# x's halves first on SyncE's queue, W1 behind them without a gate, a table late, and norm to gather half by half

## The chip, the cores and the metric

The kernel runs on all 8 NeuronCores of one Trainium2 chip, one launch, each core working on its own slice of the input with the same weights and without any exchange. Engines of a core: TensorE (PE; its weight loads are listed as PEld), VectorE (DVE), ScalarE (ACT), GpSimd (POOL) and SyncE (SP); 16 DMA engines serve the queues of SyncE (q1) and ScalarE (q10). The metric is the device time of the slowest core in microseconds; a kernel's time is the median of its runs. Two kernels are told apart from about 2% on.

## The reference, cut to what matters

x is (8, 512, 256) in float32, one row of the 8 per core: 512 tokens of 256 numbers.

```python
x = x + 0.5 * ffn(layernorm(x))          # FFN0
x = x + attention(layernorm(x))          # 4 dilated branches, 16 heads of 16, segments of 128
x = x + 0.5 * ffn(layernorm(x))          # FFN1, the same weights

def ffn(x):                              # groups of 32 tokens, 32 experts x 4 sets = 128 choosers
    logits = einsum('bntd,des->bntes', grouped, Wc) + bc + tie
    perm = (logits == max over the 32 tokens of the group)     # each chooser picks one token
    permuted = einsum('bntd,bntes->bnesd', grouped, perm)      # the gather
    inner = relu(einsum('bnesd,esdf->bnesf', permuted, W1) + b1)
    result = einsum('bnesf,esdf->bnesd', inner, W2) + b2
    return einsum('bnesd,bntes->bntd', result, perm)           # back to the tokens
```

W1 and W2 are 128 x 256 x 32 floats each, 4 MB (4.2 million bytes) each; a core reads them once and keeps them.

## The kernel before, in words

A core's 512 tokens lie in 4 tiles of 128 (NT = 4); a half is two tiles, 256 tokens (TH = 2, HT = 256), and 8 groups of 32 tokens. Everything stays in SBUF between the stages: layernorm 0, FFN0, layernorm 1, attention, layernorm 2, FFN1. The program is written out engine by engine: each of the five blocks is the exact order in which that engine issues, and semaphores tie them together. There is no planner.

One FFN runs so. `statistics(ln, h)` (line 323, DVE) makes mean and variance of a half's two tiles; `deviations` (230, ScalarE) takes the root; `normalize` (337, DVE) takes the reciprocal and writes xn. `turn_xn` (494, PE) transposes xn, two 128 x 128 blocks for each tile, into PSUM, `columns` (235, ScalarE) copies a half of them to xT. PE then puts the bias and the tie-break into the logits' bank with a product of two rows (`shift`, line 508, the tile `shift` coming by a DMA of its own) and adds the logits of a half with two matmuls (line 512; in the trace each float32 product of this kind shows as two). DVE reduces the maximum of each group (351) and compares (353): choiceT. PE transposes it (520), ScalarE copies the first half's choice (254), DVE the second's (357), and PE gathers the chosen tokens with 32 matmuls for each half (529). ScalarE and DVE share the evacuation of the 8 gathered banks into PT (259, 362): three of the first half on ScalarE and one on DVE, two and two of the second. All of these lie ahead of the first layer.

The two layers go in four groups of 4 MB / 4 of W1 and of W2: `first_layer(g)` waits for w1's piece g (546), adds 64 trace matmuls (554); DVE adds b1 (367); PE turns the hidden rows (564); ScalarE applies relu (264); `second_layer(g)` (567, 32 trace matmuls of line 575) waits for w2's piece g; DVE turns the result's blocks (374) and then, after all four groups, brings them back to the choosers (379); PE adds them to the tokens (588). The order on PE is first_layer 0 and 1, turn_hidden 0, first_layer 2, second_layer 0, turn_hidden 1, first_layer 3, second_layer 1, turn_hidden 2, [FFN0 alone: wait for s_set 11], second_layer 2, turn_hidden 3, tokens_own 0, second_layer 3.

That wait (601, 602) is for GpSimd's small products from the table `rest` (lines 196 to 205): masked biases for the attention and b2h = 0.5 b2, which `tokens_own` (581) uses.

`keep_warm(bank, n)` (488) issues n products of zeros of 512 columns on PE whose result nobody reads; WARM holds their counts at each place. FILL (721) does 60 small ones at the start.

Queues. SyncE issues x's first half, waits for the table `first` (192 KB: the identity and Wc, line 168), then W1 in four pieces of 1 MB with b1 (0.5 MB) behind the first of them, then W2 in four pieces, and then, each after a group of FFN0's second layer, the four pieces of W_qkv, and W_o and the last biases. ScalarE issues first, shift, x's second half and rest at its start. Each queue hands its transfers over in order.

Weights that arrive in FFN0 are at hand in FFN1.

Of the kernel before, what the change touches and what calls it, by code (L numbers as in the profile page):

```python
# [21 lines left out]
P = 128  # L22
# [4 lines left out]
TOK = 512  # L27
NT = TOK // P
HALVES = 2
TH = NT // HALVES  # L30
HT = TOK // HALVES
# [26 lines left out]
BRANCH_WEIGHT = 1.0 / DIL  # L58


WARM = {"stage": (9, 4, 10), "xn": (0, 5, 5), "xT": 2, "end": 2, "tokens": ((2, 2, 5), (2, 2, 2)), "choice": (2, 2), "chosen": 2}


FILL = 60
# [6 lines left out]
def macaron(nc, ins, out):  # L71
# [13 lines left out]
    shift = nc.alloc_sbuf_tensor("shift", [2, NX + HT], F32)  # L85
    rest = sb("rest", sum(REST.values()))
# [6 lines left out]
    idf = part(first, FIRST, "idf")  # L93
# [6 lines left out]
    x = sb("x", NT, D)  # L100
    xn = sb("xn", NT, D)
    xT = sb("xT", C, TOK)
# [60 lines left out]
    with block:  # L163
        @block.sync
        def _(sp):

            sp.dma_start(x[:, 0:TH], ins["x"][0:HT].rearrange("(t p) d -> p t d", p=P)).then_inc(s_x[0], 16)
            sp.wait_ge(s_first, 16)
            for g in range(NQR):
                sp.dma_start(w1[:, g * OQ:(g + 1) * OQ], ins["w1"][:, g * OQ:(g + 1) * OQ], max_dma_last_dim=PIECE).then_inc(s_w1[g], 16)  # L170
                if g == 0:
                    sp.dma_start(b1[:], ins["b1"], max_dma_last_dim=PIECE).then_inc(s_b1, 16)
            for g in range(NQR):
                sp.dma_start(w2[:, g * QD:(g + 1) * QD], ins["w2"][:, g * QD:(g + 1) * QD], max_dma_last_dim=PIECE).then_inc(s_w2[g], 16)
            for i in range(DIL):
                sp.wait_ge(s_yp, i + 1)
                sp.dma_start(wqkv[:, i], ins["wqkv"][:, i], max_dma_last_dim=PIECE).then_inc(s_wqkv[i], 16)
            sp.dma_start(wo[:], ins["wo"], max_dma_last_dim=PIECE).then_inc(s_wo, 16)

            sp.dma_start(bv[:], ins["bv"], max_dma_last_dim=PIECE).then_inc(s_bv, 16)  # L180
            sp.dma_start(bo[:], ins["bo"]).then_inc(s_bo, 16)

            for t in range(NT):
                sp.wait_ge((s_x_act, s_x_dve)[t % 2], (NT, 0)[t % 2] + t // 2 + 1)
                sp.dma_start(out[t * P:(t + 1) * P], x[:, t]).then_inc(s_out, 16)
            sp.wait_ge(s_out, 16 * NT)
# [35 lines left out]
        def _(act):  # L222
            act.dma_start(first[:], ins["first"]).then_inc(s_first, 16)
            act.dma_start(shift[:], ins["shift"]).then_inc(s_shift, 16)
            act.dma_start(x[:, TH:NT], ins["x"][HT:TOK].rearrange("(t p) d -> p t d", p=P)).then_inc(s_x[1], 16)
            act.dma_start(rest[:], ins["rest"]).then_inc(s_rest, 16)
            act.wait_ge(s_set, 1)
            act.activation(scratch[:], eps[:], ACT.Sqrt)

            def deviations(ln, h):  # L230
                act.wait_ge(s_aggr, NT * ln + (h + 1) * TH)
                act.activation(std[:, h * TH:(h + 1) * TH], mv[:, h * TH:(h + 1) * TH, 1], ACT.Sqrt,
                               bias=eps[:, 0:1]).then_inc(s_std, 1)

            def columns(ln, h):

                act.wait_ge(s_xn_turned, NT * ln + (h + 1) * TH)
                psum = PS[:, h].rearrange("p (c m) -> p c m", c=C)
                if ln == 1:
                    mh = M // HALVES  # L240
                    act.activation(xT[:].rearrange("p c (i m) -> p c i m", i=DIL)[:, :, :, h * mh:(h + 1) * mh],  # L241
                                   psum.rearrange("p c (m i) -> p c i m", i=DIL), ACT.Copy).then_inc(s_xT, 1)
                else:
                    act.activation(xT[:, :, h * HT:(h + 1) * HT], psum, ACT.Copy).then_inc(s_xT, 1)

            def ffn(f):
                ln = 2 * f
                if f == 0:
                    for h in range(HALVES):
                        deviations(ln, h)  # L250
                for h in range(HALVES):
                    columns(ln, h)
                act.wait_ge(s_choice_turned, HALVES * f + 1)
                act.activation(choice[:, 0:TH].rearrange("p t (x o) -> p t x o", x=X2), PS[:, CH[0], 0:HT].rearrange("p (t o x) -> p t x o", t=TH, x=X2), ACT.Copy
                               ).then_inc(s_choice[0], 1)
                for h in range(HALVES):
                    act.wait_ge(s_gat, HALVES * f + h + 1)
                    for g in range(ACT_GROUPS[h]):
                        act.activation(by_group[:, h, :, g], PS[:, h * G + g].rearrange("p (t c x o) -> p t c x o", t=TH, c=C, x=X2),  # L259
                                       ACT.Copy).then_inc(s_PT_act, 1)  # L260

                for g in range(NQR):
                    act.wait_ge(s_ht, NQR * f + g + 1)
                    act.activation(hT[:, g].rearrange("p q w -> p (q w)"), PS[:, HTP[g % 2], 0:QD * P], ACT.Relu, scale=0.5  # L264
                                   ).then_inc(s_hT, 1)
                if f == 1:
                    for t in range(0, NT, 2):
                        act.wait_ge(s_sum, NT + t + 1)
                        act.activation(x[:, t], PS[:, TOKB[t], 0:D], ACT.Copy).then_inc(s_x_act, 1)
# [44 lines left out]
            projected(2)  # L314
            act.activation(scratch[:], eps[:], ACT.Sqrt)
            projected(3)
            deviations(2, 0)
            deviations(2, 1)
            ffn(1)

        @block.vector
        def _(dve):
            def statistics(ln, h):
                tiles = range(h * TH, (h + 1) * TH)
                if ln == 0:
                    dve.wait_ge(s_x[h], 16)
                for t in tiles:
                    if ln == 1:
                        dve.wait_ge(s_x_act, t + 1)
                    elif ln == 2:  # L330
                        dve.wait_ge(s_added, t + 1)
                    dve.bn_stats(st6[:, t], x[:, t]).then_inc(s_stat, 1)  # L332
                for t in tiles:
                    dve.wait_ge(s_stat, NT * ln + t + 1)
                    dve.bn_aggr(mv[:, t], st6[:, t]).then_inc(s_aggr, 1)
# [112 lines left out]

            for h in range(HALVES):
                statistics(0, h)  # L450
            for h in range(HALVES):
                normalize(0, h)
            dve.wait_ge(s_first, 16)
            ffn(0)
# [20 lines left out]
                normalized(i)  # L475
            dve.wait_ge(s_spread, DIL)
            dve.wait_ge(s_xb, NT)
            for h in range(HALVES):
                for t in range(h * TH, (h + 1) * TH):
                    dve.tensor_tensor(x[:, t], PS[:, RES[t], 0:D], x[:, t], ALU.add).then_inc(s_added, 1)  # L480
                statistics(2, h)
            normalize(2, 0)
            normalize(2, 1)
            ffn(1)

        @block.tensor
        def _(pe):
            def keep_warm(bank, products):


                for _ in range(products):
                    pe.matmul(PS[:, bank], idle[:, 0:P], idle[:], start=True, stop=True)  # L492

            def turn_xn(ln, bank):
                for t in range(NT):
                    if t == TH:
                        keep_warm(bank, WARM["xn"][ln])
                    pe.wait_ge(s_xn, NT * ln + t + 1)
                    for c in range(C):
                        at = c * HT + t % TH * P  # L500
                        op = pe.transpose(PS[:, t // TH, at:at + P], xn[:, t, c * P:(c + 1) * P], idf)  # L501
                    op.then_inc(s_xn_turned, 1)

            def ffn(f):
                turn_xn(2 * f, 3)
                pe.wait_ge(s_shift, 16)
                for h in range(HALVES):
                    pe.matmul(PS[:, LG[h], 0:HT], shift[:, 0:NX], shift[:, NX:NX + HT], start=True, stop=False)
                for h in range(HALVES):
                    pe.wait_ge(s_xT, HALVES * 2 * f + h + 1)  # L510
                    for c in range(C):
                        op = pe.matmul(PS[:, LG[h], 0:HT], wc[:, c], xT[:, c, h * HT:(h + 1) * HT],  # L512
                                       start=False, stop=c == C - 1)
                    op.then_inc(s_logit, 1)
# [16 lines left out]
                                               choice[g * GT:(g + 1) * GT, h * TH + t], start=True, stop=True)  # L531
                    op.then_inc(s_gat, 1)

                keep_warm(3, WARM["choice"][0])
                turn_choice(0)
                keep_warm(3, WARM["choice"][1])
                gather(0)
                turn_choice(1)
                gather(1)
                pe.wait_ge(s_PT_act, sum(ACT_GROUPS) * f + ACT_GROUPS[0])  # L540
                keep_warm(0, WARM["chosen"])
# [181 lines left out]
            pe.wait_ge(s_first, 16)  # L723
            ffn(0)
            keep_warm(2, WARM["stage"][1])
            turn_xn(1, 2)
            keep_warm(7, WARM["xT"])
            pe.wait_ge(s_xT, HALVES * 2)
            queries_keys(0)
# [84 lines left out]
```

## Time and profile before

| | us |
|---|---|
| median of 3 runs | 130.9 |
| the three runs | 129.15, 130.9, 131.01 |
| the profiled execution, its own time | 129.31 |
| its span on the slowest core (core 7) | 127.5 |
| spans of the eight cores | 122.5 (core 5) to 127.5 (core 7) |
| busy on core 7: PE, DVE, ACT, POOL | 109.4, 74.6, 32.2, 11.6 |
| bytes moved on core 7 | 15.45 MB, 121 GB/s over the span |

The page and the trace are those of one execution. Times in them count from the first instruction of a core. The span ends with the last instruction; the execution's own time also has what lies around the span. "PEclk" is the granted clock of TensorE in tenths of full speed; its two levels are 1.2 and 2.4 GHz, 5 and full in that row. In the chain of waits each line is one stretch of the work that ended last, in order of time; "issue" is time in which the engine waited for nothing that the profile shows. A row of the timeline ends with the idle time ahead of the instruction and with what released it. Some matmul records are missing, so counts can be short by a few.

### The profile page before, as it was taken

Reading aid. Unit: us, or ns where it says so; the run is one execution under the profiler, and the core shown is the slowest. Engines: PE = TensorE matmul, PEld = TensorE weight load, DVE = VectorE, ACT = ScalarE, POOL = GpSimd, SP = SyncE. Lnnn points to the kernel's source line nnn. Section 1 sums busy time; section 2 is a strip of 40 time slices with the busy share of each in tenths; the row PEclk is TensorE's granted clock in tenths of the full one; section 3 lists DMA queues with packets and bytes.
Section 4 is the critical chain, followed back from the end, with each engine's and each line's share of the span. In section 5 each row is a group of like instructions: output and inputs, shape, how many; then the busy total and the mean of one; then the engine's idle time right before and its main releaser. Section 6 shows DMA issues by size and latency. Waiting matters only on the chain.

```text
span 127.5 us, 3784 instructions; the slowest of 8 cores (122.5 to 127.5 us)
## 1 busy us (share of the span) xinstructions
PE 109.4 (86%) x1716; PEld 70.9 (56%) x1716; DVE 74.6 (59%) x152; ACT 32.2 (25%) x68; POOL 11.6 (9%) x25
## 2 busy tenths in 40 slices
PE   5969987709849989999999999998959969989891
PEld 5336555604516352469988887764427638656520
DVE  0370534203536299817999979674590563399991
ACT  1341044100011003370021555747022181111020
POOL 8061000000000000000033075000000000000000
PEclk9995589975785699999999999999999999999999
DMA  2879999999998869920000000000000000000013
GB/s 50 240 176 321 321 331 316 312 336 320 285 322 222 245 161 226 368 83 3 5 0 0 0 5 5 0 8 0 0 0 0 5 0 5 0 5 5 0 41 123
DMA packets 8467, 15.45 MB, mean 121 GB/s; under 512 B 386, under 2 KB 1796, under 8 KB 8452
## 3 DMA queue, kind: packets, MB, share of 16 engines
q1 hardware_dynamic: 7888, 14.55, 37.7%
q10 hardware_dynamic: 564, 0.67, 2.1%
q8 instruction: 13, 0.21, 0.7%
q14 instruction: 2, 0.02, 0.0%
HBM read 14.70 MB, written 0.52 MB: 119 GB/s over the span
## 4 chain that ended last, share of the span: by engine, by line
PE 70%; DVE 16%; issue 6%; DMA 4%; ACT 2%
PE PS L575 10%; PE PS L554 8%; PE PS L492 6%; PE PS L621 6%; DVE back L379 5%; PE PS L512 4%; PE PS L529 4%; DMA x<-in_x 4%; PE PS L681 4%; PE PS L651 4%; PE PS L696 3%; DVE pool_b L374 3%; PE PS L634 3%; PE PS L564 3%; DVE st L332 3%
## 5 line engine op out<-in xcount | busy, mean ns | idle before, releaser
L374 DVE STREAM_TRANSPOSE pool_b<-PS 128x512 f32<-128x512 f32 x16 | 15.6, 1049 | 9.6 <-PE PS L575 9.6
L492 PE MATMUL PS<-idle 128*128 128x512 bf16 x64 | 19.7, 429 | 0.0
L554 PE MATMUL PS<-w,pool_a 128*32 128x64 f32 x512 | 10.4, 238 | 5.6 <-issue 3.8
L575 PE MATMUL PS<-w,hT 64*32 64x256 f32 x256 | 12.7, 479 | 2.7 <-issue 2.2
L554 PEld LDWEIGHTS PS<-w,pool_a 128*32 128x32 f32 x512 | 9.3, 146 | 7.5 <-issue 4.7
L420 DVE TENSOR_REDUCE mw<-PS 128x4 f32<-128x512 f32 x16 | 10.1, 683 | 1.0 <-PE PS L651 0.9
L492 PEld LDWEIGHTS PS<-idle 128*128 128x128 bf16 x64 | 5.9, 107 | 8.6 <-issue 5.8
L286 ACT ACTIVATE pool_a<-PS 128x512 f32<-128x512 f32 x16 | 8.3, 604 | 7.4 <-PE PS L681 7.4
L264 ACT ACTIVATE hT<-PS 128x256 f32<-128x256 f32 x8 | 3.1, 387 | 27.7 <-PE PS L564 27.7
L367 DVE TENSOR_TENSOR back<-PS,b 128x256 f32<-128x256 f32 x8 | 3.4, 422 | 10.7 <-PE PS L554 10.7
L379 DVE STREAM_TRANSPOSE back<-pool_b 128x1024 f32<-128x1024 f32 x8 | 9.3, 1214 | 0.1
L575 PEld LDWEIGHTS PS<-w,hT 64*32 64x32 f32 x256 | 4.8, 126 | 7.4 <-issue 5.5
L210 POOL TENSOR_TENSOR va<-va,bv 128x256 f32<-128x256 f32 x4 | 2.9, 730 | 61.8 <-ACT va L278 61.8
L621 PE MATMUL PS<-xT,wqkv 128*128 128x128 f32 x64 | 7.9, 280 | 0.3 <-ACT xT L241 0.3
L621 PEld LDWEIGHTS PS<-xT,wqkv 128*128 128x128 f32 x64 | 7.4, 192 | 1.0 <-ACT xT L241 0.7
L332 DVE BATCH_NORM_STATS2 st<-x 128x6 f32<-128x256 f32 x12 | 4.5, 410 | 5.3 <-DMA x<-in_x 5.3
L351 DVE TENSOR_REDUCE mx<-PS 128x8 f32<-128x256 f32 x4 | 1.7, 424 | 8.1 <-PE PS L512 8.1
L259 ACT ACTIVATE pool_a<-PS 128x512 f32<-128x512 f32 x10 | 5.3, 597 | 3.9 <-PE PS L529 3.9
L588 PE MATMUL PS<-back,choiceT 128*32 128x256 f32 x64 | 5.1, 391 | 1.3 <-DVE back L379 1.3
L501 PE MATMUL PS<-first,xn 128*128 128x128 f32 x24 | 4.0, 285 | 2.6 <-DVE xn L342 2.6
L512 PE MATMUL PS<-xT,first 128*128 128x256 f32 x16 | 5.8, 523 | 0.0
L529 PE MATMUL PS<-choice,xn 32*128 32x128 f32 x128 | 4.7, 284 | 1.1 <-DVE choice L357 1.0
(74 smaller groups left out, 151.1 us busy)
## 6 DMA issues: line engine op xcount, KB each, us to landing
w<-in_w SPq DMA_DIRECT2D x8, 1024.0 KB, 16.5
wqkv<-in_wqkv SPq DMA_DIRECT2D x4, 768.0 KB, 7.5
wo<-in_wo SPq DMA_DIRECT2D x1, 1024.0 KB, 11.2
b<-in_b SPq DMA_DIRECT2D x1, 512.0 KB, 8.2
bv<-in_bv SPq DMA_DIRECT2D x1, 512.0 KB, 11.9
out<-x SPq DMA_DIRECT2D x4, 128.0 KB, 1.8
x<-in_x SPq DMA_DIRECT2D x1, 256.0 KB, 4.6
x<-in_x ACTq DMA_DIRECT2D x1, 256.0 KB, 4.1
```

The source lines that it names most:

```text
L259: act.activation(by_group[:, h, :, g], PS[:, h * G + g].rearrange("p (t c x o) -> p t c x o", t=TH, c=C, x=X2), ACT.Copy).then_inc(s_PT_ac ...
L286: act.activation(prob[:, i % 2, b].rearrange("p s q -> p (s q)"), PS[:, ST[i][b]], ACT.Exp).then_inc(s_exp, 1)
L332: dve.bn_stats(st6[:, t], x[:, t]).then_inc(s_stat, 1)
L374: dve.transpose(by_octet[:, g, o], PS[:, 2 * (g % 2) + o].rearrange("p (q d s) -> p q d s", q=QD, d=DB)).then_inc(s_blocks, 1)
L379: dve.transpose(z[:, t * G:(t + 1) * G], blocks[:, t * G:(t + 1) * G]).then_inc(s_z, 1)
L420: dve.tensor_reduce(rows[:, :, :, b * RB], PS[:, SM[i][b]].rearrange("p (c o k) -> p c o k", c=C, o=2), AX.X, ALU.max).then_inc(s_mw, 1)
L492: pe.matmul(PS[:, bank], idle[:, 0:P], idle[:], start=True, stop=True)
L512: op = pe.matmul(PS[:, LG[h], 0:HT], wc[:, c], xT[:, c, h * HT:(h + 1) * HT], start=False, stop=c == C - 1)
L529: op = pe.matmul(PS[:, h * G + g, at:at + NX], xn[g * GT:(g + 1) * GT, h * TH + t, c * P:(c + 1) * P], choice[g * GT:(g + 1) * GT, h * TH ...
L554: op = pe.matmul(PS[k * 32:(k + 1) * 32, HID[g % 2], at:at + XF], PT[:, c, :, :, xs].rearrange("p x n -> p (x n)"), w1[:, g * OQ + m, c, k ...
L575: op = pe.matmul(PS[k * 32:(k + 1) * 32, 2 * (g % 2) + o, q * D:(q + 1) * D], hT[o * XF:(o + 1) * XF, g, q, k * 32:(k + 1) * 32], w2[o * X ...
L621: op = pe.matmul(PS[:, QK[i], e * M:(e + 1) * M], wqkv[:, i, c, e * P:(e + 1) * P], xT[:, c, i * M:(i + 1) * M], start=c == 0, stop=c == C ...
```

## The change

SyncE now issues both halves of x, and W1 right behind them without waiting for `first`. ScalarE issues only `first` and `shift`. `rest` goes on SyncE's queue behind W2's third piece. On DVE, normalize of a half follows its statistics directly (layernorm 0), and in layernorm 2 the second half's statistics stand behind the first half's normalize. ScalarE takes deviation and columns of the first half, then of the second. PE turns one half of xn, adds its shift product and its logits, then turns the other half; the first choice is turned ahead of the second half's logits, and the gather of the first half stands ahead of the second choice. The counts of the fills change: none between the two turns of FFN0 and FFN1 (0 and 5 before), two behind the first shift product, one ahead of the second gather in place of two and two ahead of the two turns of the choice, and 12 instead of 10 at the end of the attention. Between FFN0 and the attention the order stays (5 fills between the two turns of xn).

```diff
@@ WARM
-WARM = {"stage": (9, 4, 10), "xn": (0, 5, 5), "xT": 2, "end": 2, "tokens": ((2, 2, 5), (2, 2, 2)), "choice": (2, 2), "chosen": 2}
+WARM = {"stage": (9, 4, 12), "xn": 5, "shift": 2, "xT": 2, "end": 2, "tokens": ((2, 2, 5), (2, 2, 2)), "choice": 1, "chosen": 2}
@@ SyncE
-            sp.dma_start(x[:, 0:TH], ins["x"][0:HT].rearrange("(t p) d -> p t d", p=P)).then_inc(s_x[0], 16)
-            sp.wait_ge(s_first, 16)
+            for h in range(HALVES):
+                sp.dma_start(x[:, h * TH:(h + 1) * TH], ins["x"][h * HT:(h + 1) * HT].rearrange("(t p) d -> p t d", p=P)
+                             ).then_inc(s_x[h], 16)
@@ SyncE, in the loop over W2's pieces
+                if g == 2:
+                    sp.dma_start(rest[:], ins["rest"]).then_inc(s_rest, 16)
@@ ScalarE
-            act.dma_start(x[:, TH:NT], ins["x"][HT:TOK].rearrange("(t p) d -> p t d", p=P)).then_inc(s_x[1], 16)
-            act.dma_start(rest[:], ins["rest"]).then_inc(s_rest, 16)
...
-                if f == 0:
-                    for h in range(HALVES):
-                        deviations(ln, h)
                 for h in range(HALVES):
+                    deviations(ln, h)
                     columns(ln, h)
...
-            deviations(2, 0)
-            deviations(2, 1)
             ffn(1)
@@ DVE
             for h in range(HALVES):
                 statistics(0, h)
-            for h in range(HALVES):
                 normalize(0, h)
...
+            add(0)
+            statistics(2, 0)
+            add(1)
             normalize(2, 0)
+            statistics(2, 1)
             normalize(2, 1)
@@ PE, ffn(f)
-                keep_warm(3, WARM["choice"][0])
+                turn_xn(2 * f, 0)
+                pe.wait_ge(s_shift, 16)
+                shifts(0)
+                keep_warm(3, WARM["shift"])
+                logits(0)
+                turn_xn(2 * f, 1)
+                shifts(1)
                 turn_choice(0)
-                keep_warm(3, WARM["choice"][1])
+                logits(1)
                 gather(0)
                 turn_choice(1)
+                keep_warm(CH[0], WARM["choice"])
                 gather(1)
```

Here shifts(h) and logits(h) are the bodies of the two loops that stood at lines 507 to 514, and add(h) is the loop of lines 479 and 480.

## Rows read from the trace of the kernel before

**Rows 1.** Page of core 7, map in 40 slices of the span
```profile
PEclk9995589975785699999999999999999999999999
...
GB/s 50 240 176 321 321 331 316 312 336 320 285 322 222 245 161 226 368 83 3 5 0 0 0 5 5 0 8 0 0 0 0 5 0 5 0 5 5 0 41 123
```

**Rows 2.** Chain of waits, core 7, first feed-forward part: start, duration (us), what
```profile
24.78 3.75 issue
...
34.62 1.66 issue
```

**Rows 3.** Page of core 7, queues: packets, MB, share of 16 engines
```profile
q8 instruction: 13, 0.21, 0.7%
```

**Rows 4.** Chain of waits, core 5, first feed-forward part
```profile
9.39 17.80 DMA w<-in_w
...
27.32 1.96 PE PS L575 x32
...
32.51 1.30 issue
```

**Rows 5.** Chain of waits, core 7, second feed-forward part
```profile
91.41 0.66 DVE st L332 x2
92.07 0.22 DVE mv L335 x2
...
95.12 1.08 PE PS L492 x5
96.19 0.44 PE PS L501 x4
96.63 1.05 PE PS L508 x4
97.69 1.93 PE PS L512 x8
...
100.73 1.17 PE PS L529 x32
101.91 0.38 PE PS L520 x2
...
102.31 0.43 DVE choice L357
...
105.42 2.16 PE PS L554 x124
...
114.02 1.12 PE PS L575 x32
```

**Rows 6.** Timeline, core 7, second part: start, duration, work, idle before
```profile
94.36 0.76 PE L501 MATMUL PS<-first,xn 128*128 128x128 f32 x4 [1.50 <-DVE xn L342]
```

**Rows 7.** Timeline, core 7, front of the first part
```profile
5.11 0.38 SPq L170 DMA_DIRECT2D w<-in_w  x1
5.31 0.75 DVE L332 BATCH_NORM_STATS2 st<-x 128x6 f32<-128x256 f32 x2 [5.31 <-DMA x<-in_x]
...
7.32 0.36 POOL L198 TENSOR_TENSOR bqm<-rest 128x8 f32<-128x8 f32 x1 [4.21 <-DMA rest<-in_rest]
...
7.78 1.52 PE L501 MATMUL PS<-first,xn 128*128 128x128 f32 x8 [1.05 <-DVE xn L342]
...
9.10 0.85 POOL L205 TENSOR_SCALAR b2h<-rest 128x256 f32<-128x256 f32 x1
...
21.24 2.16 PE L554 MATMUL PS<-w,pool_a 128*32 128x64 f32 x128 [0.92 <-ACT pool_a L259]
```

**Rows 8.** Timeline, core 5, front of the first part
```profile
7.56 1.52 PE L501 MATMUL PS<-first,xn 128*128 128x128 f32 x8 [0.64 <-DVE xn L342]
...
17.87 2.16 PE L554 MATMUL PS<-w,pool_a 128*32 128x64 f32 x128 [0.92 <-ACT pool_a L259]
```

**Rows 9.** Issues of line 174 from 13 to 17 us, core 7: second and third piece of W2
```profile
L174 SPq DMA_DIRECT2D w<-in_w x2: 1080/2334/3587, 13.3 to 16.9; - x2
...
DMA to landing us min/median/max: 17.1/17.3/17.4
```

More of the change, by code:

```diff
@@ L477, in _, with add @@
             dve.wait_ge(s_xb, NT)
-            for h in range(HALVES):
+            def add(h):
                 for t in range(h * TH, (h + 1) * TH):
                     dve.tensor_tensor(x[:, t], PS[:, RES[t], 0:D], x[:, t], ALU.add).then_inc(s_added, 1)
-                statistics(2, h)
+            add(0)
+            statistics(2, 0)
+            add(1)
             normalize(2, 0)
+            statistics(2, 1)
             normalize(2, 1)
@@ L492, in keep_warm, with turn_xn @@
                     pe.matmul(PS[:, bank], idle[:, 0:P], idle[:], start=True, stop=True)
[L494 to L497, printed above, removed]
+            def turn_xn(ln, h):
+                for t in range(h * TH, (h + 1) * TH):
                     pe.wait_ge(s_xn, NT * ln + t + 1)
@@ L500, in turn_xn, with shifts, logits @@
                         at = c * HT + t % TH * P
-                        op = pe.transpose(PS[:, t // TH, at:at + P], xn[:, t, c * P:(c + 1) * P], idf)
+                        op = pe.transpose(PS[:, h, at:at + P], xn[:, t, c * P:(c + 1) * P], idf)
                     op.then_inc(s_xn_turned, 1)
             def ffn(f):
-                turn_xn(2 * f, 3)
-                pe.wait_ge(s_shift, 16)
-                for h in range(HALVES):
+                def shifts(h):
                     pe.matmul(PS[:, LG[h], 0:HT], shift[:, 0:NX], shift[:, NX:NX + HT], start=True, stop=False)
-                for h in range(HALVES):
+                def logits(h):
                     pe.wait_ge(s_xT, HALVES * 2 * f + h + 1)
@@ L725, in _ @@
             keep_warm(2, WARM["stage"][1])
-            turn_xn(1, 2)
+            turn_xn(1, 0)
+            keep_warm(2, WARM["xn"])
+            turn_xn(1, 1)
             keep_warm(7, WARM["xT"])
```

## The prediction

> **What bounds the kernel now.** I read the map of slices first, then the chain of waits, then both feed-forward parts in the timeline. The map shows two regimes: from 9.6 to 38 us the DMA engines move 285 to 336 GB/s, then 161 to 368 up to 54, and TensorE's clock falls in several slices; after 57 us they are almost idle and the clock stays full [rows 1]. So the first feed-forward part (FFN0) runs while some 9 MB of weights arrive, the second (FFN1) finds everything on the chip. The chain says what FFN0 waits for. On core 7, the slowest, two pieces carry no waiting partner at all: 3.75 us "issue" at 24.78 and 1.66 us at 34.62 [rows 2]. Both lie in the middle of a group of matmuls, where the code has no wait (54 matmuls of line 554 before the first, 10 after). Counted along PE, 10 + 32 + 2 + 64 + 18 = 126 matmuls lie between them, each with a weight load: about 252 instructions, so I read them as PE waiting for its own instructions. The queue that carries these moved 13 packets with 0.21 MB [rows 3], 16 KB each. On core 5, whose front was quicker, the chain instead holds 17.80 us of transfer for the first piece of W2, to 27.19, and the second layer starts at 27.32 [rows 4]. FFN0 is thus held by three things of nearly one size: arrival of bytes, fetching of instructions behind those bytes, and the front (norm to gather). In FFN1 the front alone sets the start of the first layer: PE works from 94.36 to 105.42, 11.06 us [rows 5, 6].
>
> The Trainium skill (Runtime: NRT & Kernel Launch, Instruction fetch mechanics) says that instructions come in blocks of 16 KiB, 256 of them, the next fetched while one executes, which mostly hides it. The trace agrees with the block and not with the hiding. If it were hidden, the two gaps of 3.75 and 1.66 us would be something that earlier bytes remove, and the sum below would be 5.4 us lower; that is the last rival.
>
> **FFN1, part by part.** Its prices are in the chain, and in one row for the first four transposes [rows 5, 6].
> DVE: the statistics of the second half (0.66 + 0.22 = 0.88 us) move behind the first half's normalize. The first xn is ready 0.88 earlier, and PE's first transpose starts at 94.36 - 0.88 = 93.48. The fill ahead of it goes from 10 to 12 products of 1.08/5 = 0.216 us, 0.43 more; PE stood idle 1.50 before that transpose, and 1.50 - 0.88 - 0.43 leaves 0.19: cost nothing, and 0.43 at most if the transpose were ready earlier.
> PE now does, without a gap: first four transposes 0.76, two shift products (1.05/2 = 0.53), two fills 0.43, the first half's four logit matmuls (1.93/2 = 0.97), four transposes 0.44, two shift products 0.53, two transposes of choice (0.38/2 = 0.19), four logits 0.97, gather of the first half 1.17, two transposes of choice 0.19. Sum 6.18; I add 0.3 for hand-overs (each costs 0.02 to 0.05, and the transposed choice reached DVE's copy 0.4 after its 0.38 group began, 101.91 to 102.31). DVE's copy of the second choice starts at 93.48 + 6.48 = 99.96. From that copy to the first layer nothing changes: 102.31 to 105.42, 3.11. The first layer starts at 103.07, 2.35 earlier.
> Does a waiting partner fit under this? The second half's statistics end near 94.7, its deviation now stands behind ScalarE's xT copy and so comes near 95.2, and xn near 96.1; PE wants it at 93.48 + 2.69 = 96.17. That is tight: if it is late by a few tenths, the gain is as much smaller. Bounds: 1.8 (0.5 late) to 2.8 (the 0.3 not paid and the fill not needed). I take 2.35. In the old order both halves' logits stood ahead of every choice; what DVE and ScalarE do on a half now lies under PE's work on the other, and the evacuations of the first half (three on ScalarE) end before the second gather does.
>
> **FFN0, the bytes.** SyncE waits for the table "first" and issues W1 only at 5.11 [rows 7]; a slice of the map is 127.5/40 = 3.19 us, and the engines move 240 GB/s in the second and 176 in the third (3.2 to 9.6 us), 321 from there on [rows 1]. Without the gate W1 stands right behind x. At 321 in both slices (81 + 145) x 3.19 us = 0.72 MB more would move by 9.6, worth 2.2 us. The table rest (409 words on 128 partitions, 0.21 MB) leaves the front of the stream and goes behind W2's third piece: 0.65 us more for everything ahead of it. So W1 and the first three pieces of W2 land 2.85 earlier, the fourth 2.2. Bounds: nothing (if x, first and W1, now all together in the first 5 us, only share the 240 GB/s of the second slice) and 3.5.
> **FFN0, the front.** Core 7: DVE starts on x at 5.31, PE at 7.78, first layer at 21.24: 13.46 us from PE's start. Core 5: 7.56 to 17.87: 10.31 [rows 7, 8]. The work is the same. On core 7 the granted clock lay at 0.5 in the fourth and fifth slice, the lower of the two levels [rows 1]; core 5's time is the one at full clock, since FFN1's 11.06 hold five fills (1.08) that FFN0 lacks. The new front from PE's start is 103.07 - 93.48 = 9.6 at full clock. Its start needs no second half of x: first xn 0.42 earlier, PE at about 7.3. That gives 16.9 at full clock and, with the 3.15 of the half clock on top, 20.0 on a core like 7. PE's idle time before the first transpose, 1.05 us, shrinks to 0.6, so I expect fewer half stretches and take 17 to 18.5, a gain of 3 or so on a slow core and 1 on core 5. x's second half no longer stands behind first on ScalarE's queue but straight behind the first half on SyncE's. That the table first now shares the engines with W1 is hidden as long as it lands before 7.3; SyncE's issue at 5.11, which waited for it, says that it had landed then.
> **FFN0, the instructions.** The block with the rest of the first layer is asked for one block earlier in the order, 126 matmuls before the gap: 54 + 2 + 128 lie between the first layer's start and the gap, so 58 in, at 22.2, if PE asks as it enters the block before; PE goes on at 28.53: 6.3 us; the next took 28.53 to 36.28, 7.75 [rows 2]. Both delays stay while the weights stream. So the whole of FFN0 behind the front moves with it: the first gap ends at about 18 + 1 + 6.3 = 25.3, and W2's first piece is there at 27.2 less 2.85 = 24.4 [rows 4]; on core 7 too, whose second piece came at 13.3 + 17.4 = 30.7, a piece (1.05 MB at 321 GB/s) being 3.3 [rows 9]. The second ends at about 33. Three limits move by 3.3, 2.85 and about 3 on a slow core; I take 2.9. Bounds: 1.0 (core 5's front gain) to 4.0.
> **The late table.** rest feeds POOL's small products, 7.32 to 9.95, 2.63 us [rows 7], and PE waits for these before the third group of the second layer. W2's third piece landed at 16.9 + 17.1 = 34.0 [rows 9]; rest follows by 0.65, less 2.85: 31.8, POOL done at 34.5. PE wants it after the second gap's end, 36.28, and the 14 matmuls (of 32 in 1.96) and two transposes behind it: 37.5 at the least, less 2.9: 34.6. Cost nothing, but with hardly any cover; each microsecond of delay costs one. Bounds: 0 and 1.
> Between the two parts the order is the same (5 fills between the turns as before), W_qkv is asked for by the second layer's groups and so moves with them. Cost nothing.
>
> **The sum.** The profiled execution took 129.31 us, 127.5 of span and 1.8 around it. 129.31 - 2.9 - 2.35 = 124.1. The three runs shown lie at 129.15 to 131.01 with their median at 130.9; the profiled one is near the lowest. Cores 5 and 7 differ in where half stretches fall, so runs will too, and one profile cannot say on which side of the median it lies; I put about half of the 1.6 between on top: 125.0 us.
>
> **The rivals.**
> A. The front is quicker but FFN0 ends no earlier: byte arrival or instruction blocks come when they did, since the streams only contend sooner. For: core 5 started its first layer 3.4 us before core 7 and left the second gap at 33.81, only 2.5 before core 7 [rows 2, 4]; a fast front is partly paid back in waits. Against: here the bytes move too. Then only FFN1's 2.35 stays: 130.9 - 2.35 = 128.6, within 2%.
> B. Slower: the clock in FFN1. The fills between its first transpose and the second gather go from nine to three, and the light work (transposes, shift products) now alternates with the logits. If the clock falls to half in this front and stays so to the end of the second layer: front +3.15 (core 7 against core 5), four second-layer groups at 1.96 instead of 1.12 us, +3.4 [rows 4, 5], first layer's second part as much as 1.5: 8.0. It decides as soon as half clock lasts over more than the front: 125.0 + 8.0 = 133.0, slower by 1.6 to 2%. Against: the PE idle time falls along with the fills and FFN1 had the full clock throughout [rows 1].
> C. rest lands behind all weights instead of behind the third piece, at 34.0 + 3.3 - 2.2 = 35.1, and PE waits for POOL: from 32.0 on it costs its delay, 3.1 us: 128.1.
> D. The gaps are no fetches and go with earlier bytes: 125.0 - 5.4 = 119.6.
>
> **Chances.** Forecast 0.75, A 0.12, B 0.04, C 0.05, D 0.04. Within 2%, about what a measurement of this kernel can tell from no change, means 128.3 to 133.5. A is on that side, B mostly (a worse clock goes over it), C just under. Faster 0.86, same 0.12, slower 0.02. The forecast's own range is 123.0 to 127.0 (the bounds of the two parts, and the clock). Down to D a little, and up to C and near A: 122.5 to 128.3.
>
> **What the profile after would show.** W1's first piece issued before 2.5 us and no dip from 6 to 8; the first layer at 16.5 to 19; the "issue" gap still there, 10 or 9 matmuls before the end of its third group, ending near 25; PE's third second-layer group not waiting for POOL; in FFN1 9.6 us from first transpose to first layer and no slice under full clock. Wrong would be: the first gap ending after 27.5, the weights landing when they did, FFN1's front over 10.5 us, or a clock of 0.5 in it.

## The result, and the profile after

The changed kernel takes 125.46 us (median of 4 runs, 125.34 to 125.59) against 130.45 for the kernel before (4 runs, 129.15 to 131.01): ratio 0.967, 95% interval 0.963 to 0.972. The profiled executions took 129.31 and 125.48 us, spans 127.5 (core 7) and 123.7 (core 2). Ratios here and below leave disturbed runs out, medians are over all runs; kernels measured together are compared by their ratios to the kernel before.

The forecast was 125.0, with 5.25 us between the two profiled executions; it was 3.83. Cut at the first product that brings rows back to the tokens (end of FFN0) and at FFN1's first transpose and first layer, on the slowest core of each:

| | before, core 7 | after, core 2 | gained | forecast |
|---|---|---|---|---|
| start to the tokens' first product in FFN0 | 47.44 | 45.70 | 1.74 | 2.9 |
| from there to FFN1's first transpose | 46.92 | 46.06 | 0.86 | 0.88 |
| transpose to first layer | 11.06 | 9.70 | 1.36 | 1.47 |
| first layer to the end | 22.1 | 22.2 | -0.2 | 0 |

So FFN1 gave 2.1 of the 2.35 and FFN0 1.7 of the 2.9. FFN1, in the chain of waits of core 2 (beside [rows 5, 6]):

```profile
90.33 0.22 DVE mv L332 x2
90.55 0.64 DVE x L477 x2
91.19 0.08 DVE rstd L336
...
91.76 0.76 PE PS L500 x4
92.52 0.62 PE PS L505 x2
93.15 0.54 PE PS L493 x2
93.68 0.86 PE PS L510 x4
94.55 0.44 PE PS L500 x4
94.98 0.62 PE PS L505 x2
95.61 0.37 PE PS L518 x2
95.98 0.86 PE PS L510 x4
96.84 1.10 PE PS L527 x32
97.95 0.38 PE PS L518 x2
98.33 0.02 issue
98.35 0.44 DVE choice L354
...
101.46 2.16 PE PS L559 x123
```

The chain has the items of the forecast in their order, and no partner stands in it between 91.76 and 98.33: the second half's xn was in time. The sum from the first transpose to DVE's copy is 6.59 where 6.48 was forecast, the tail 3.11 as before. The items alone make 6.55 where 6.18 was listed; above all the two turns of the choice took 0.37 and 0.38 where 0.19 stood.

FFN0, in the map of slices (beside [rows 1]):

```profile
PEclk9999999958975699999999999999999999999999
...
GB/s 47 233 279 285 338 343 317 313 358 260 261 261 283 325 142 274 338 122 3 5 0 0 0 5 5 0 8 0 0 0 0 5 0 5 5 0 5 0 42 127
```

The dip of the third slice is filled (176 before, 279 now), and so is the hole in the clock in the fourth and fifth: the front ran at the upper level. But from 28 to 37 us, slices ten to twelve, the engines move 260 and 261 GB/s where they moved 320, 285 and 322. The timeline of core 2 (start, duration, what, and in brackets the idle time ahead and what ended it; beside [rows 7]):

```profile
1.71 0.47 SPq L171 DMA_DIRECT2D w<-in_w  x1
...
7.08 0.67 PE L500 MATMUL PS<-first,xn 128*128 128x128 f32 x4 [1.14 <-DVE xn L339]
...
16.75 2.15 PE L559 MATMUL PS<-w,pool_a 128*32 128x64 f32 x128 [0.92 <-ACT pool_a L258]
...
23.85 0.39 PE L559 MATMUL PS<-w,pool_a 128*32 128x64 f32 x9 [3.58 <-issue]
...
34.26 0.66 PE L580 MATMUL PS<-w,hT 64*32 64x256 f32 x13 [3.73 <-issue]
...
36.14 1.96 PE L580 MATMUL PS<-w,hT 64*32 64x256 f32 x32 [0.85 <-POOL b2h L208]
...
40.36 1.96 PE L580 MATMUL PS<-w,hT 64*32 64x256 f32 x32
```

The first layer starts at 16.75, 4.5 us before core 7's 21.24, and the first gap ends 4.7 earlier (23.85 for 28.53). The second ends only 2.0 earlier: the block took 10.4 us from 23.85 to 34.26 where 7.75 was forecast. Then PE stands once more, for POOL. The chain of waits of core 2 shows why, and goes round PE altogether:

```profile
18.42 15.54 DMA rest<-in_rest
...
35.27 0.83 POOL b2h L208
...
36.14 1.96 PE PS L580 x32
```

The table rest landed at 33.96, not at 31.8, and PE waited for POOL on all eight cores: it stood 0.7 to 2.4 us ahead of that group, 0.85 on core 2, where it had stood 0.52 before (the hand-over through ScalarE). Of the 4.5 us of the front 1.7 were left at the end of FFN0. The gain there is a narrowing: the tokens' first product came at 42.4 to 47.4 on the eight cores before and at 44.0 to 45.7 after. The middle of the eight did not move (44.9 and 44.8), although its first layer started 4.6 us earlier (21.3 and 16.7); the slowest core counts.

### The profile page after: what moved, and what is told of

Its sections match the earlier page's. It is cut to its first block, busy times and chain, and to the rows that moved or that the text cites. A ratio compares the mean times of both kernels' runs of the same rounds, so it can differ in the third digit from the quotient of the medians.

```text
span 123.7 us, 3774 instructions; the slowest of 8 cores (122.4 to 123.7 us)
## 1 busy us (share of the span) xinstructions
PE 103.6 (84%) x1711; PEld 67.6 (55%) x1711; DVE 75.0 (61%) x152; ACT 32.0 (26%) x68; POOL 11.0 (9%) x25
## 4 chain that ended last, share of the span: by engine, by line
PE 52%; DVE 14%; SPq 14%; DMA 13%; issue 2%; ACT 2%; POOL 2%; DVEq 0%
DMA rest<-in_rest 13%; SPq L175 9%; PE PS L580 7%; PE PS L626 5%; DVE back L376 5%; PE PS L493 4%; SPq L171 4%; PE PS L686 4%; PE PS L656 4%; PE PS L559 4%; PE PS L701 3%; DVE pool_b L371 3%; PE PS L639 3%; PE PS L712 3%; PE PS L593 2%; PE PS L527 2%
## 5 line engine op out<-in xcount | busy, mean ns | idle before, releaser
L493 PE MATMUL PS<-idle 128*128 128x512 bf16 x59 | 16.7, 400 | 0.0
L559 PE MATMUL PS<-w,pool_a 128*32 128x64 f32 x512 | 9.5, 229 | 5.4 <-issue 3.6
L559 PEld LDWEIGHTS PS<-w,pool_a 128*32 128x32 f32 x512 | 8.6, 144 | 7.3 <-issue 4.5
L580 PEld LDWEIGHTS PS<-w,hT 64*32 64x32 f32 x256 | 4.8, 124 | 11.1 <-issue 8.1
L493 PEld LDWEIGHTS PS<-idle 128*128 128x128 bf16 x59 | 4.9, 101 | 8.1 <-issue 5.5
L406 DVE SCALAR_TENSOR_TENSOR pool_b<-PS,rest,bqm 128x256 f32<-128x256 f32 x8 | 3.5, 479 | 3.4 <-PE PS L626 3.4
L586 PE MATMUL PS<-b2h,choiceT 128*128 128x256 f32 x16 | 5.5, 427 | 0.0
L587 PE MATMUL PS<-x,first 128*128 128x256 f32 x16 | 5.2, 411 | 0.0
```

The costliest lines, as they stand in the source:

```text
L559: op = pe.matmul(PS[k * 32:(k + 1) * 32, HID[g % 2], at:at + XF], PT[:, c, :, :, xs].rearrange("p x n -> p (x n)"), w1[:, g * OQ + m, c, k ...
L580: op = pe.matmul(PS[k * 32:(k + 1) * 32, 2 * (g % 2) + o, q * D:(q + 1) * D], hT[o * XF:(o + 1) * XF, g, q, k * 32:(k + 1) * 32], w2[o * X ...
L586: pe.matmul(PS[:, TOKB[t], 0:D], choiceT[:, t * P:(t + 1) * P], b2h[:], start=True, stop=False)
```

## The experiments

The theories at the start: (1) the order gives the gain, both FFN1 and the clock of the front; (2) ungated weights buy little; (3) the late table holds PE up; (4) the gaps without a partner are blocks of instructions. Medians in us, beside them that of the kernel before, measured together with them. Experiments 1 to 4 were one series.

**1. The table early again.**

```diff
             act.dma_start(shift[:], ins["shift"]).then_inc(s_shift, 16)
+            act.dma_start(rest[:], ins["rest"]).then_inc(s_rest, 16)
...
-                if g == 2:
-                    sp.dma_start(rest[:], ins["rest"]).then_inc(s_rest, 16)
```

> The changed kernel, but with the table rest issued on ScalarE's queue behind shift, as before. Theory (the late table has a price): in the changed kernel PE's third group of the second layer started at 36.14 on POOL's b2h, 1.9 us after the second gap's end at 34.27, where 14 matmuls and two transposes would let it start at 35.6 to 35.9 at half clock and at 34.7 at full. With rest early no core waits for POOL there, W1 and the first W2 pieces land 0.65 us later, and the time is 0.3 to 1.2 us under the changed kernel's 125.5. Rival (the table only stands in a gap that something else sets): within 0.3 us of 125.5, since the second gap ends 0.65 later with the bytes. If the late table buys more than it costs: 126 or more.

125.34 (before 130.18), ratio 0.977 with 0.961 to 0.993: too wide to say anything against 125.46. In its profile no core waits for POOL at that place. But two of eight cores had a front at half speed and started the first layer at 18.8 and 22.1 instead of 16.0 to 17.3, and the core of 22.1 was the slowest. The price of the table needed a cut with nothing else in it (5).

**2. The new order with the old queues.**

```diff
+            sp.dma_start(x[:, 0:TH], ...)
+            sp.wait_ge(s_first, 16)
-            for h in range(HALVES):
-                sp.dma_start(x[:, h * TH:(h + 1) * TH], ...)
...
+            act.dma_start(x[:, TH:NT], ...)
+            act.dma_start(rest[:], ins["rest"]).then_inc(s_rest, 16)
...
-                if g == 2:
-                    sp.dma_start(rest[:], ins["rest"]).then_inc(s_rest, 16)
```

> The new order on all engines with the old queues (x's second half on ScalarE behind first and shift, then rest; SyncE waits for first ahead of W1). Theory (most of the gain is the order): the second feed-forward part gives its 2.35 us, the first one's front is at full clock because PE idles less, first layer at 17 to 18.5, but the gaps behind it are set by instruction blocks and bytes, so the first part ends 0 to 1.5 us earlier than before: 126.2 to 128. Rival (the queues carry the first part's gain): only 2.35 stays, 128 or more.

125.41 against 125.34 for experiment 1 and 130.18 before: better than either theory said. The interval of its ratio, 0.981 (0.946 to 1.015), is too wide to say so; but each of its four runs (124.6 to 126.3) lies under each of the seven of the kernel before (127.4 to 130.5). As far as the slowest core shows, the gain is there without the new queues. The first layer starts at 16.3 to 16.9 on all eight cores.

**3. The new queues with the old order.** The kernel before with what SyncE and ScalarE issue in the changed kernel; all other orders as before.

> The old order with the new queues (both halves of x and W1 ungated on SyncE, rest behind W2's third piece). Theory (bytes alone buy little): the weights land 1 to 2.5 us earlier at first and at the same time from W2's third piece on, as in the changed kernel, and the table costs up to 1 us; the second part is as before: 129.5 to 131 against 130.4. Rival (bytes set the first part): 1.5 to 3 us under the kernel before, 127.5 to 129.

129.85 against 130.18, ratio 1.016 (0.993 to 1.038): no gain, and the rival's 1.5 to 3 us are out. The first layer starts at 17.3 to 21.9 over the cores (17.9 to 23.4 before). W1's first piece did land earlier, by 0.7 us on the mean of the cores (10.7 for 11.4), and the time did not follow. The late table does not hide a gain here: on the slowest cores PE comes later than POOL (0.52 us of idle time ahead of the third group, as before), and only cores 1 and 7 wait for it.

In the middle of the eight cores the new queues even seem to cost. The tokens' first product came at 46.8 in the middle (44.9 before), and the median of the eight spans lies at 126.2 to 126.8 over its four runs, against 123.9 to 125.9 for the kernel before and 120.2 to 121.9 for experiment 2, both measured together with it. Experiment 1 (121.2 to 122.8) lies over 2 too, but overlaps it.

**4. Few products at the start.**

```diff
-            for _ in range(FILL):
-                pe.matmul(PS[:, 3, 0:16], idle[:, 0:P], idle[:, 0:16], start=True, stop=True)
-            keep_warm(3, WARM["stage"][0])
+            keep_warm(3, 4 + WARM["stage"][0])
```

> The changed kernel with its 60 products of 16 columns at the start replaced by 4 of 512 columns, about the same 1.7 us on PE but 56 matmuls and their loads (112 instructions) fewer. Theory (the gaps without a partner are instruction blocks of 256): both gaps move 56 matmuls later in the work. A gap falls some 115 matmuls into the first layer's first two groups, the next 13 matmuls into the fourth group of the first layer, the next late in the second layer or in the tokens' part; none 9 or 10 matmuls before the end of the third group, none 18 into the second group of the second layer. The time moves by up to 2 us either way, more likely down, as the last block of the part is asked for earlier. Rival (the gaps belong to the bytes or to those very instructions): they stay where they are, 9 or 10 matmuls before the end of the third group and 14 before the end of the second layer's second.

126.0, ratio 0.985 (0.976 to 0.994). The timeline of core 7:

```profile
16.20 1.93 PE L559 MATMUL PS<-w,pool_a 128*32 128x64 f32 x113 [0.92 <-ACT pool_a L258]
22.93 0.47 PE L559 MATMUL PS<-w,pool_a 128*32 128x64 f32 x15 [4.79 <-issue]
...
23.88 1.94 PE L559 MATMUL PS<-w,pool_a 128*32 128x64 f32 x64
...
27.64 0.46 PE L559 MATMUL PS<-w,pool_a 128*32 128x64 f32 x12
29.35 1.05 PE L559 MATMUL PS<-w,pool_a 128*32 128x64 f32 x52 [1.25 <-issue]
...
31.36 0.44 PE L569 MATMUL PS<-first,back 128*128 128x128 f32 x2
...
35.91 1.53 PE L580 MATMUL PS<-w,hT 64*32 64x256 f32 x24 [4.11 <-POOL b2h L208]
```

The third group of the first layer, cut after 54 or 55 matmuls before, runs its 64 through; the gaps stand after 113 matmuls of the first two groups and after 12 of the fourth, where 115 and 13 were forecast from the count of removed instructions alone. The first of these gaps is there on all eight cores, the second on four; on the other four PE had waited 1.2 to 3.1 us for W2's first piece in between. Bytes and data are the same, so the gaps belong to the count of instructions: they are PE waiting for its next block. And PE was ready for the second layer's third group at 31.8 and stood 4.11 us for POOL.

The next four, the changed kernel itself among them, were measured together.

**The changed kernel again.**

> The changed kernel once more, as the measure for the others of this call: 125.0 to 126.0.

126.97 (before 131.19), ratio 0.9635 (0.959 to 0.968); the kernel before took longer here too, so the microseconds were off and the ratio agrees with 0.967. On core 2, the slowest, the front ran at half speed (first layer at 22.4): its first four logit matmuls took 1.91 us where 1.03 is usual.

```profile
10.92 1.91 PE L510 MATMUL PS<-xT,first 128*128 128x256 f32 x4
```

The granted clock of this core reads 1.00 all through this front, as it does on the core of 22.1 in experiment 1. On both the nine opening fills already took 4.00 us (3.03 on core 2 of the first profile), so they were slow from the start and did not fall. Cores 3 and 4 of the first profile took 4.00 us there too, but took 1.03 us for the same logits.

**5. The wait for POOL where its result is read.**

```diff
-                if f == 0:
-                    pe.wait_ge(s_set, 11)
                 second_layer(2)
                 turn_hidden(3)
+                if f == 0:
+                    pe.wait_ge(s_set, 11)
                 tokens_own(0)
```

> The changed kernel with PE's wait for POOL's small products moved from ahead of the second layer's third group to ahead of the first product that reads them (b2h). Theory (the late table holds PE up, on core 2 to 36.14, and nothing else does at that place): the third group starts 1 to 2.5 us earlier, when W2's third piece has landed (32.4 to 33) and the second gap has ended (33.1 to 34.3), and the clock's half stretch has less work in it; 0.7 to 2 us under the changed kernel. Rival (W2's fourth piece at 36.8 to 37.6 sets the end of the part anyway, or the clock takes it back): within 0.4 us of the changed kernel.

125.5 (seven runs, 123.5 to 134.6), ratio 0.948 (0.942 to 0.954), clear of the changed kernel's interval: 1.5% or 2.0 us of 131. Its slowest core (4):

```profile
33.90 0.66 PE L580 MATMUL PS<-w,hT 64*32 64x256 f32 x13 [1.57 <-issue]
...
35.40 1.82 PE L580 MATMUL PS<-w,hT 64*32 64x256 f32 x32 [0.47 <-ACT hT L263]
...
35.90 0.85 POOL L208 TENSOR_SCALAR b2h<-rest 128x256 f32<-128x256 f32 x1
...
37.63 1.06 PE L586 MATMUL PS<-b2h,choiceT 128*128 128x256 f32 x2
...
39.29 1.09 PE L580 MATMUL PS<-w,hT 64*32 64x256 f32 x32
```

POOL ends at 36.75, 1.35 us after the group had started and 0.9 before b2h is read. The tokens' first product comes at 41.8 to 43.8 (changed kernel, measured together with it: 44.5 to 47.3). So the wait of the late table at its old place cost about 2 us. Only a part of it is idle time (0.85 us on core 2 of the changed kernel, 0.47 here): the fourth group took 1.09 or 1.10 us on all eight cores here, and 1.96 on cores 2 and 3 of the changed kernel, whose granted clock was still at the lower level. Nor is the wait wholly gone: cores 6 and 7 stood 0.85 and 0.61 us for b2h, but they were not the slowest.

**6. Few fills and the table early** (edits of 4 and 1 together).

> Few fills at the start (the kernel before this call with 4 products of 512 columns for the 60 small ones) and rest early on ScalarE's queue. Theory: with few fills PE had reached the third group of the second layer at 30.4 to 31.6 and stood there until 35.3 to 36.3 for POOL alone; W2's third piece was there at 32.0 to 32.6. With rest early the group starts at 32.7 to 33.5, and the fourth waits for W2's last piece, at about 37: 1 to 2.5 us under the changed kernel. Rival (the block of instructions or the clock sets the end): within 0.5 us of it.

124.88, ratio 0.951 (0.948 to 0.954): the middle of the theory. Core 2:

```profile
30.97 0.44 PE L568 MATMUL PS<-first,back 128*128 128x128 f32 x2
34.59 1.96 PE L579 MATMUL PS<-w,hT 64*32 64x256 f32 x32 [3.19 <-DMA w<-in_w]
```

The wait on this core is now one for bytes: W2's third piece let the group start at 34.6, not at 32.7 to 33.5, with rest ahead of it.

**7. Few fills and the table behind W2's second piece.**

```diff
-                if g == 2:
+                if g == 1:
                     sp.dma_start(rest[:], ins["rest"]).then_inc(s_rest, 16)
```

(on top of the edit of 4)

> Few fills and rest behind W2's second piece instead of its third. Theory: rest lands at 29 to 30, POOL is done at 31.5 to 32.5, ahead of W2's third piece, so the third group starts at 32.7 to 33.5 as with rest early, while W1 and the first two pieces of W2 are not held up by 0.65 us: equal to the few-fill kernel with rest early or up to 0.5 us quicker. Rival (the table's landing stays behind, since what is issued on the queue lands together with the piece behind it): as the few-fill kernel with rest late, within 0.5 us of the changed kernel or over it.

125.31, ratio 0.955 (0.951 to 0.959). The table landed at 30.0 on core 3 as forecast and POOL was done at 32.1, but W2's third piece let the group start only at 34.9:

```profile
31.25 0.85 POOL L208 TENSOR_SCALAR b2h<-rest 128x256 f32<-128x256 f32 x1
34.94 1.96 PE L580 MATMUL PS<-w,hT 64*32 64x256 f32 x32 [4.14 <-DMA w<-in_w]
```

Not quicker than 6: PE stands for bytes in the slowest core of both.

The last four again were measured together (before 131.15).

**8. Few fills and the wait moved** (edits of 4 and 5 together).

> Few fills at the start and PE's wait for POOL moved to the first product that reads its result; rest late. Theory: both blocks of time in the first part go that are not bytes: the third group of the second layer starts with W2's third piece, at 32.5 to 33.3, and the last block of instructions comes before it is wanted. The same as the kernel with the moved wait alone or up to 1 us under it (ratio to the kernel before 0.940 to 0.950). Rival (W2's last piece at 37 to 38 sets the end of the part, whatever comes before): the ratio of the moved wait alone, 0.948, or worse by what the new places of the gaps cost.

125.3, ratio 0.959 (0.954 to 0.964): no better than the moved wait alone, worse if anything. PE reached b2h before POOL had made it, and stood there on all eight cores, 0.2 to 2.5 us. Core 1, the slowest:

```profile
33.42 1.96 PE L580 MATMUL PS<-w,hT 64*32 64x256 f32 x32 [2.46 <-issue]
...
36.72 1.22 PE L586 MATMUL PS<-b2h,choiceT 128*128 128x256 f32 x2 [0.72 <-POOL b2h L208]
```

**9. The new order in FFN1 alone.** The kernel before, with the new bodies taken where f is 1 and the old ones where f is 0.

```diff
+                if f == 0:
+                    turn_xn(2 * f, 0)
+                    turn_xn(2 * f, 1)
+                    ...
+                else:
                     turn_xn(2 * f, 0)
                     pe.wait_ge(s_shift, 16)
                     shifts(0)
```

> The kernel before with the new order in the second feed-forward part alone (all engines, fills, deviations, statistics); queues and the first part as before. Theory: PE goes from its first transpose to the first layer in 9.6 to 9.8 us instead of 11.06, and that first transpose comes 0.9 earlier after the attention: 2.2 to 2.5 us under the kernel before, which is 0.981 to 0.983 of it. Rival (the half clock takes part of it back with fewer fills): under 1.5 us, ratio over 0.988.

128.27 against 131.15, 2.9 us or 0.978 by the medians. No interval stands beside it, but each of its eight runs (125.7 to 128.9) lies under each of the eleven of the kernel before (129.9 to 131.8). The size is read from the profile (core 4): 94.83 to 104.53, 9.70 us, as in the changed kernel.

```profile
94.83 0.76 PE PS L506 x4
...
104.53 2.17 PE PS L581 x127
```

**10. The new order in FFN0 alone** (the mirror of 9, old queues).

> The kernel before with the new order in the first feed-forward part alone, old queues. Theory (the two parts add up to what the new order gave with old queues, 4 to 5 us): 1.5 to 3 us under the kernel before, ratio 0.977 to 0.988; the clock is at its upper level on every core from the first transposes to the gap of missing instructions, and the first layer starts at 16.5 to 18. Rival (behind the front the part is held by bytes and instruction blocks, so that its end does not move): ratio over 0.99.

128.66, ratio 0.986 (0.979 to 0.993): 1.9 us by the ratio, 2.5 by the medians. The first layer starts at 16.5 to 17.1 on seven cores; the eighth fell to half clock in the front (18.9) and was the slowest, 128.5 of span against 122.0 to 125.1. With the 2.9 of 9 the medians add up to 5.4, where 2 gave 4.8 at once: the two parts add up within the spread of the runs.

**11. The changed kernel without the three fills.**

```diff
-... "shift": 2, ... "choice": 1, ...
+... "shift": 0, ... "choice": 0, ...
```

> The changed kernel without the three fills in each front (two behind the first shift product, one ahead of the second gather). Theory (PE's short idle time between its light instructions is what lets the clock fall): with 0.43 and 0.2 us more idle time in each front, some cores fall to half clock there again, the first layer starts later on these by 1 to 3 us, and the time is 0.5 to 3 us over the changed kernel. Rival (the order alone keeps PE busy enough, the fills are idle weight): 0 to 0.6 us under it, all cores at full clock up to the first gap.

126.34, ratio 0.967 (0.961 to 0.974), as the changed kernel. The first gap now stands after 58 matmuls of the third group instead of 55: three fills fewer moved it by three. One core of eight fell to half clock in FFN0's front; its windows (the figure behind the busy times is the granted clock, then DMA share and GB/s):

```profile
8.00:12.00 4.00, 3.94 (x15) 2.64 (x16) 2.77 (x10) 0.97 (x3) 0.00 (x0) 0.73 0.93 279
12.00:16.00 4.00, 4.00 (x24) 2.52 (x27) 0.69 (x2) 0.79 (x2) 0.00 (x0) 0.50 0.99 333
```

Its first layer started at 20.6. One of eight had a slow front with the fills too (the changed kernel's second profile), so these profiles don't tell what the fills are worth.

The moved wait (5) beats both kernels; experiment 6 can't be told from it (0.951 and 0.948), and few fills on top of it (8) did no better.

## Why the prediction was right, and where its steps were off

The time lay where it was forecast, 125.46 for 125.0, but partly by luck: the sum gave 5.25 us and the profiles 3.83, and the 0.9 put on top for the difference between the profiled execution and the median took up most of the rest. The profiled execution of the changed kernel lies on its median, so nothing there answers to the 0.9.

- FFN1: right in mechanism and nearly in size; 2.35 forecast, 2.06 measured, and alone (9) the same 9.70 us. The rest is 0.11 up to DVE's copy and 0.2 behind the first layer. The items were less right than their sum: 0.38 us is one turn of a choice ([rows 5], `x2`), and the list took half of it, twice; the items came to 0.37 more than listed, and the 0.3 put on for hand-overs, of which the chain has 0.02, covered it. Rival B did not happen: on no core was a slice of FFN1 under full clock, even without fills (11), but for the very last slice of the span (0.7 to 0.8 on some cores).
- FFN0, the front: the first layer at 16.75 instead of "17 to 18.5". In the profiles of the new order it started at 15.8 to 17.3 on all eight cores in five (the first, 2, 4, 6, 8), on seven in five (the second, 5, 7, 10, 11) and on six in one (1); the slow ones started at 18.8 to 22.4, so the loss is real. That it is PE's shorter idle time that keeps the clock up was argued and is not shown, since the order changed with it. For it: each of the five cores whose granted clock fell to 0.50 (one each in 1, 5, 7, 10, 11) had stood 1.2 to 1.8 us before its first transpose. Against it as the only cause: eight others stood 1.3 to 1.8 us and did not fall, and with the old order core 1 of the kernel before stood only 0.66 us and fell (first layer at 19.6).
- FFN0, the bytes: the step that failed in mechanism. "0.72 MB more would move by 9.6" took a full rate of 321 GB/s in both slices; they moved 233 and 279, so (-7 + 103) x 3.1 us = 0.3 MB. W2's last piece landed at 36.9 for 37.5, 0.6 us earlier and not 2.2, and later slices moved fewer bytes than before. Experiments 2 and 3 show no gain from the queues on the slowest core: 125.41 without them, 129.85 with them alone.
- FFN0, the instructions: "Both delays stay while the weights stream" was wrong for the second: 10.4 us instead of 7.75. An earlier request did not bring the block as much earlier. Core 5 of the kernel before showed it: its block came 9.2 after 24.64, which I weighed under rival A and left out of the sum. Rival A is in fact what the middle of the eight cores shows: a front 4.6 us quicker, and FFN0 ending where it did (44.8 for 44.9). The 1.7 us come from the slowest cores alone.
- The late table: "cost nothing, but with hardly any cover" was wrong. It landed at 33.96 for 31.8 and cost about 2 us (5). This comes near rival C, priced at 3.1 and given 0.05, though the table landed ahead of W2's last piece (36.9) and not behind it. In the second profile of the changed kernel PE stood for POOL over the old 0.52 us on four of the eight cores, up to 2.1 us, but not on the slowest. The term "2.9" for FFN0 should have been 1.7.
- Rival D (gaps that earlier bytes remove) is out: the gaps moved with the count of instructions (4). The Trainium skill (Runtime: NRT & Kernel Launch, Instruction fetch mechanics) names the block of 256 instructions; the 126 matmuls between the gaps, each with its weight load, agree with it to two matmuls. That page also says that the fetch is mostly hidden: this holds here in FFN1, where the DMA engines are almost idle (0.08 us of gap on core 2), and not while the weights stream (3.6 and 3.7 us).

Open: why the engines move less from 28 to 37 us when the weights start earlier, and how long a block waits behind other transfers as a function of what. No kernel here changed either alone. Open too: what lets the clock of one core's front fall and not that of another.

## What to carry to other kernels

Where several limits of nearly one size stand side by side (front, bytes, instruction blocks, one table), an edit that moves one of them by 4.5 us is worth what the next allows; walk the whole stage once more with each of them as the last. A transfer that is put late needs its consumer's wait to be as late as the data allows: here the same table cost about 2 us at one place of the wait, and one group later nothing on the slowest core. And order work in halves on all engines at once: PE's chain then holds nothing but PE's work.

## What the runs showed of the hardware that was not expected

- With the weights streaming, PE got its next block of instructions 6.3 to 10.4 us after it had entered the one before (6.3 if, as the forecast has it, the first was asked for at 22.2; 10.4 from 23.85 to 34.26). The places of the stalls are fixed by the count of PE's instructions, 126 matmuls with their weight loads apart, so a program can shift them: 56 matmuls fewer moved them by 54 and 55, three fewer by three (a few records are missing).
- W1's first piece was issued 3.4 us earlier (1.71 for 5.11) and landed 1.3 earlier (11.1 for 12.4 on the slowest cores). W2's last piece was issued 3.6 later (21.6 for 18.0) and landed 0.6 earlier (36.9 for 37.5).
- The granted clock of FFN0's front can differ from core to core in one execution of one program: at the upper level on seven cores, at the lower on the eighth (5, 7, 10 and 11), which reached the first layer 2 to 5 us later.
- A front can be slow with a granted clock of 1.00 in the rows: core 2 of the changed kernel's second profile and core 1 of experiment 1 took 1.91 us for 1.03 and reached the first layer 5 to 6 us late. Whether the row misses something or the cause is another stays open; the durations of equal matmuls are to be read beside it.
